# Leaving out the semaphore waits of an engine on its own earlier work, but for read-after-write on VectorE

**Profile.** How to read it: one execution, slowest core, us unless ns; L and a number is a source line. 1 busy time by engine, 2 the same in 40 slices (tenths; PEclk the granted TensorE clock), 3 DMA queues, 4 the chain that set the end, 5 groups by cost and what they waited for, 6 DMA issues and landing times.

```text
span 1705.7 us, 16658 instructions; the slowest of 8 cores (1683.0 to 1705.7 us)
## 1 busy us (share of the span) xinstructions
PE 1182.3 (69%) x5384; PEld 480.6 (28%) x5480; DVE 495.5 (29%) x666; ACT 459.5 (27%) x776; POOL 23.2 (1%) x47
## 2 busy tenths in 40 slices
PE   0347663899952999947753777279998179994765
PEld 0022221344420444312221222024443034431222
DVE  0251224221248023260125220621212721425111
ACT  0344432112120100134544434212222111011453
POOL 0000000000000000000000000000000000000000
PEclk9958886899975999978875888689999579997898
DMA  9600000233220233450110000003442014430011
GB/s 143 157 1 1 1 1 0 37 75 74 43 45 0 53 73 73 86 139 0 50 50 1 1 1 0 1 14 61 75 74 35 16 25 75 77 71 0 1 50 50
DMA packets 14306, 73.75 MB, mean 43 GB/s; under 512 B 2576, under 2 KB 2576, under 8 KB 8720
## 3 DMA queue, kind: packets, MB, share of 16 engines
q0 software_dynamic: 6208, 55.58, 18.3%
q1 hardware_dynamic: 8016, 17.10, 2.9%
HBM read 119.86 MB, written 8.39 MB: 75 GB/s over the span
## 4 chain that ended last, share of the span: by engine, by line
PE 59%; DVE 15%; ACT 14%; issue 6%; DMA 4%; another core or an unknown queue 1%; DVEq 0%; ACTq 0%; POOL 0%; SPq 0%; POOLq 0%
ACT h L502 10%; PE pb L511 9%; PE pb L774 7%; PE pb L1057 7%; PE pb L828 7%; PE pb L1009 6%; PE pb L805 6%; PE pb L979 6%; DVE varb L391 3%; DVE hn L940 3%; DMA wslot<-ip_blob 3%; PE pb L493 2%; DVE hn L931 2%; DMA y<-outb 1%; DVE xcur_sb L660 1%
## 5 line engine op out<-in xcount | busy, mean ns | idle before, releaser
L502 ACT ACTIVATE h<-pb,consts_sb 128x512 bf16<-128x512 f32 (+1 forms) x320 | 194.3, 607 | 170.0 <-PE pb L493 144.4
L511 PE MATMUL pb<-h,ffn_sb 128*128 128x512 bf16 (+1 forms) x628 | 158.8, 415 | 92.5 <-ACT h L502 91.0
L979 PE MATMUL pb<-hn,wslot 128*128 128x512 bf16 x498 | 124.5, 398 | 71.0 <-DVE hn L940 68.1
L493 PE MATMUL pb<-h,ffn_sb 128*128 128x512 bf16 (+1 forms) x629 | 143.1, 347 | 37.1 <-ACT h L502 25.5
L774 PE MATMUL pb<-xn,wslot 128*128 128x512 bf16 (+1 forms) x740 | 131.5, 320 | 38.0 <-DVE xn L744 36.4
L845 DVE SCALAR_TENSOR_TENSOR h<-pb,consts_sb,gate 128x512 bf16<-128x512 f32 x64 | 48.0, 751 | 293.4 <-PE pb L828 293.2
L1057 PE MATMUL pb<-h,wslot 128*128 128x512 bf16 x501 | 114.8, 380 | 2.9 <-DVE h L1021 2.1
L828 PE MATMUL pb<-ph,wslot 128*128 128x512 bf16 x510 | 115.9, 379 | 0.1
L805 PE MATMUL pb<-xn,wslot 128*128 128x512 bf16 x508 | 115.5, 379 | 0.2
L511 PEld LDWEIGHTS pb<-h,ffn_sb 128*128 128x128 bf16 x640 | 62.0, 115 | 189.2 <-issue 160.0
L786 ACT CAST ph<-pb 128x512 bf16<-128x512 f32 (+1 forms) x96 | 43.6, 454 | 263.2 <-PE pb L774 263.0
(11 more groups left out here) (89 smaller groups left out, 955.5 us busy)
## 6 DMA issues: line engine op xcount, KB each, us to landing
wslot<-ip_blob POOLq DMA_DIRECT2D x16, 1536.0 KB, 12.1
wslot<-fc_blob POOLq DMA_DIRECT2D x8, 1024.0 KB, 8.5
wslot<-cp_blob POOLq DMA_DIRECT2D x8, 1024.0 KB, 8.4
wslot<-ow_blob POOLq DMA_DIRECT2D x8, 1024.0 KB, 8.5
y<-outb SPq DMA_DIRECT2D x32, 256.0 KB, 2.1
ffn_sb<-ffn_blob POOLq DMA_DIRECT2D x1, 5120.0 KB, 37.0
xcur_sb<-x SPq DMA_DIRECT2D x1, 4224.0 KB, 22.6
xcur_sb<-x SPq DMA_DIRECT2D x2, 2048.0 KB, 64.8
```

The costliest lines, as they stand in the source:

```text
L493: ii = t.matmul(pt[bi][:, :w], fftile("V1", k, m), Pb_c[0][:, k * 512:k * 512 + w], start=(k == 0), stop=(k == 1))
L502: c2 = E.inc("s", s.activation(Hqb[:, mq * 512:mq * 512 + w], pt[bi][:, :w], AF.Gelu_apprx_tanh, bias=ccol("b1", m), scale=1.0))
L511: ii = t.matmul(pt[u2[mu]][:, :w], fftile("U2", k, mu), Hqb[:, kq * 512:kq * 512 + w], start=(qq == 0 and kq == 0), stop=(qq == 3 and kq = ...
L979: ii = t.matmul(pt[bi][:, :w], ws_tile(ci, "fc", ("fc", m % 2, k)), hn[:, k * HT + t0o:k * HT + t0o + w], start=(k == 0), stop=(k == 15))
```

**Timings so far.**

- Time, median of 3 runs: 1708.28 us (1703.03 to 1708.58)
- Profiled execution: 1706.82 us, span 1705.7 us on the slowest core
- PE busy / DVE busy / ACT busy: 1182.3 / 495.5 / 459.5 us
- Gelus, L502: busy, share of the chain that ended last: 194.3 us, 10.3%
- The four FFN stretches together (554 us): PE, ACT busy: 370.65, 247.86 us
- Granted TensorE clock in them: 0.80 to 0.86
- Granted TensorE clock in 610 to 737 us (cproj, out_w): 1.00
- hn stretch, 520 to 552 us: PE, DVE busy, granted clock: 6.42, 26.86 us, 0.50

**Reference program.**

```python
x = x + 0.5 * ffn(layernorm(x))
x = x + attn(layernorm(x))
x = x + 0.5 * ffn(layernorm(x))

def ffn(x):                       # D 1024, rank 256, FF 4096
    P = x @ U1                    # 1024 -> 256
    H = gelu(P @ V1 + b1)         # 256 -> 4096
    return (H @ U2) @ V2 + b2     # 4096 -> 256 -> 1024

def attn(x):                      # I = 2048
    h, gate = split(x @ in_proj.T)
    h = (causal_grouped_conv4(h) + conv_b) * silu(gate)
    hn = layernorm(h) * ln_g + ln_b
    m = silu(hn @ fc.T + fc_b) @ cproj.T + cproj_b
    return (m + h) @ out_w.T
```

**Modification.**

`r_wait` and `w_wait` no longer make an engine wait for its own counter: for ScalarE, VectorE and TensorE a write behind an own write or read, and a read behind an own write, are left to the order of the instruction stream. A new method `dep` still waits for the last write whoever made it, and stands where a VectorE operation reads what VectorE wrote just before. Nothing else of the program is changed.

```diff
     def r_wait(self, en, buf):
-        if buf.w is not None:
+        if buf.w is not None and self.ENG_SEM[buf.w[0]] != self.ENG_SEM[en]:
             self.wait(en, self.ENG_SEM[buf.w[0]], buf.w[1])
...
     def w_wait(self, en, buf):
+        if buf.w is not None and self.ENG_SEM[buf.w[0]] != self.ENG_SEM[en]:
+            self.wait(en, self.ENG_SEM[buf.w[0]], buf.w[1])
+        for ren, rc in buf.r.items():
+            if self.ENG_SEM[ren] != self.ENG_SEM[en]:
+                self.wait(en, self.ENG_SEM[ren], rc)
+
+    def dep(self, en, buf):
         if buf.w is not None:
             self.wait(en, self.ENG_SEM[buf.w[0]], buf.w[1])
-        for ren, rc in buf.r.items():
-            self.wait(en, self.ENG_SEM[ren], rc)
...
@@ rstd_batch (three places, varb read after its write) @@
-            E.r_wait("v", B["varb"])
+            E.dep("v", B["varb"])
...
@@ prep_xn1 and p0c_tile @@
-                        E.r_wait("v", B_xn)
+                        E.dep("v", B_xn)
...
@@ dst_add, first FFN @@
-                            E.r_wait("v", B_xcur)
+                            E.dep("v", B_xcur)
...
@@ square of h for the statistics @@
-                                E.r_wait("v", B_h)
+                                E.dep("v", B_h)
...
@@ hn, second operation @@
-                            E.r_wait("v", B_hn)
+                            E.dep("v", B_hn)
...
@@ cproj, residual added into h @@
-                            E.r_wait("v", B_h)
-                            E.w_wait("v", B_h)
+                            E.dep("v", B_h)
...
@@ prep_xc3 @@
-                    E.r_wait("v", B_xc3)
+                    E.dep("v", B_xc3)
```

**Effect.** New time over old: 0.9363, so faster.

The changed kernel takes 1599.09 us (median of 10 runs) against 1707.59 us before (10 runs): the ratio is 0.9363, 95% interval 0.9348 to 0.9377, a gain of 108.5 us.

A forecast was written before the change was run, and what follows sets the result against it. The order PE, ScalarE, PE was taken to bound the kernel where the change acts. Gelu terms of 42 and 10 us plus 12 us for hn sum to 64 us, with perhaps 5 us of clock: 1640 us, 8 in 10 between 1612 and 1668.

The forecast's parts named there:

- Gelu pace in the 512-column tiles: Full FFN tiles: a gelu starts every 0.59 us, not 0.78, saving 1.3 us a quarter, 42 us in all.
- The 32-column tiles: Gelus of the 32-column FFN tiles: 0.19 us off seven steps, 1.3 us a quarter, eight quarters, 10 us.
- The hn pairs: VectorE's 64 hn pairs ahead of the fc matmuls: 0.10 us gap and perhaps 0.08 us overlap each, 12 us.
- The clock: TensorE's granted clock in the FFN: shorter idle times may give some clock back, perhaps 5 us.
- The way to the other side, a lower clock from a denser FFN: U2 and V1 lengthen by the gelus' saving, hn pairs not overlapping: 1715 us; chance of slower 0.02.
- The removed waits off the path: All other removed waits: satisfied long before or off the path, so no gain counted.

**Why the prediction was wrong in size and right in mechanism.**

The main cause of the measured outcome: ScalarE no longer waits for its own previous gelu, so that eight gelus take 4.75 us instead of 6.15 and TensorE, which waits for the eighth, idles less. That gives 55 us by itself, and another 33 us by a higher granted clock behind the shorter idle stretches: on the slowest core the U2 groups took 40.1 us more than at full speed before, and 6.9 us more after. With only ScalarE's own waits left out the kernel took 1615.21 us, ratio 0.9489; with only these put back into the changed kernel it took 1689.3 us, ratio 0.9921.

- **Gelu pace in the 512-column tiles, forecast 42 us: right.** At the full clock a quarter takes 9.03 us after and 10.45 us with the old waits, which makes 32 x 1.42 = 45 us. The overlap of about 0.1 us between activations that carry no wait on one another was read from the statistics copies of the kernel before, and held for the gelu. The Trainium skill, page "ScalarE: Activation LUTs", section "What ACT_TABLE_LOAD costs", says that back-to-back activations overlap by about 93 ns. The copies agree, 0.57 us long with starts 0.47 to 0.49 us apart. The gelus overlap somewhat more: their starts are (4.75 - 0.71) / 7 = 0.58 us apart and one lasts 0.71 us on average, an overlap of 0.13 us.
- **The 32-column tiles, forecast 10 us: right.** Quarter to quarter 3.84 us became 2.46, 8 x 1.38 = 11 us.
- **The hn pairs, forecast 12 us: right, in part by luck.** The 0.10 us gap was read from the trace, the 0.08 us of overlap was a guess that named no row; it came out as 0.75 - 0.67 = 0.08. A pair went from 1.38 to 1.20 us, 64 x 0.18 = 12 us, and the stretches that hold them became 13.0 us shorter. They kept that gain in the kernel that had ScalarE's waits back. The Trainium skill, page "VectorE: DVE Perf Modes", section "The DRAIN you can't avoid", reports eight copies that took 13.88 us with a semaphore after each and with one after the last alone, so that the semaphore cost nothing there. Here the next operation starts 0.18 us earlier behind a 0.75 us one once the wait is gone, and for this pair the measurement decides.
- **The clock, forecast "perhaps 5 us": this is the step that failed.** The whole loss was worth 40.7 us, and the change won back some 33 of it. In the kernel before with all its waits, but four extra matmuls in each idle stretch, the gelus kept their pace, PE idled 1.67 us ahead of U2, every U2 group took 3.61 us, and the FFN stretches fell from 666.7 to 626.1 us. The term could have been sized from the trace of before. On its slowest core 25 of the 32 groups of 16 took 4.8 to 6.4 us, behind idle stretches of 2.5 to 2.9 us, and 7 took 3.61: together 40.1 us more than 32 groups at full speed. The prediction saw a slow group and the idle stretch in front of it, and put down a token sum.
- **The way to the other side, a lower clock from a denser FFN: the sign was wrong.** It said that a denser FFN would be granted less clock. Denser matmuls drew more each time: 0.84 to 0.86 in the FFN stretches against 0.78 to 0.83 before, and 0.83 to 0.88 with the four extra matmuls. Its 1715 us does not follow from its own terms either: a clock loss as large as the gelus' saving and no gain at hn leave the 1708 us of before. With the idle stretch made 1.56 us longer in the changed kernel the time went to 1703.06 us, 54 us more than the added gelus cost.
- **The removed waits off the path, forecast as nothing: right for the in_proj stretches** (474.3 to 473.1 us). TensorE's own waits are no main cause: with ScalarE's back in place, leaving out the others moved the FFN stretches by 2 us. With ScalarE's already out, leaving out the others moved them by up to 6 us more (577.2 to 570.9), of which 1.3 us are seen in the 32-column quarters (2.62 against 2.46 us); the rest is not assigned to a wait, and the clock has a part in it: behind the second tile eight statistics matmuls took 3.18 us in the one kernel and 1.89 in the other.

The terms as measured, 45 + 11 of pace, 13 of hn and 33 of clock, make 102 us of the 110.3 by which the spans differ. The stretch before the first cut and the in_proj stretches add 1.5; the other 7, in the FFN stretches, are not assigned to a term. The Trainium skill, page "TensorE: Matmul & The Clock Gate", section "A second HAM failure mode: psum-queue depth-cycling", reports a kernel in which short idle times between groups of matmuls made the clock swing between its two levels. These runs show such a swing, and what it costs: in the kernel before, equal U2 groups took 3.61 us and up to 6.57 us.

What stays open is what sets the loss. At an idle stretch of 2.5 us ahead of U2, 138 of 256 groups were slow in the kernel before, but 110 of 256 in the changed kernel with one gelu more per quarter, and the clock cost 15 to 20 us there against 41. So the length of the idle stretch is not all: between these two kernels the rest of the quarter is filled more densely and V1 is one unbroken run, and these two were not told apart. Nor is it known why the cores differ, 13 to 25 slow groups of 32 in the kernel before.

**What to carry to other kernels.**

Where TensorE and another engine take turns, the wait of that engine for its own last write costs on every instruction: it takes away the overlap with the next one, 0.2 us of 0.78 here. Leave it out where nothing that was written is read or written again, as here, where the eight gelus fill different parts of one buffer and the bookkeeping knew only the whole buffer. The change kept the wait for VectorE's read-after-write, and no run here shows what leaving that out would do. When a change shortens TensorE's idle stretches, look on the slowest core for equal groups of matmuls with several durations in the trace of before and add up the excess of the slow ones over the fast: it bounds a term of the sum of its own, here 40 us, of which 33 were won.

**What the hardware showed that was not expected.**

TensorE lost clock behind idle stretches of 2.5 us between dense runs: 118 of 256 U2 groups ran at full speed with 2.53 us of idle time in front, 244 of 256 with 1.73 us, 256 of 256 with 1.67 us, 28 of 256 with 3.28 us. In the rows of the kernel with two added gelus per quarter it had the clock back by the V1 run that followed a slow group, 3.85 to 3.91 us where the changed kernel has 3.86. Four matmuls of no use in each idle stretch, 128 in all, made the kernel before 2.1% faster.
